# Run-end fetches, the last rows' buffer, count turns and floors moved inside a graph kernel

**Profiler page.** How to read it: one execution, slowest core, us unless ns; L and a number is a source line. 1 busy time by engine, 2 the same in 40 slices (tenths; PEclk the granted TensorE clock), 3 DMA queues, 4 the chain that set the end, 5 groups by cost and what they waited for, 6 DMA issues and landing times. The chain is left out here.

```text
span 825.7 us, 14465 instructions
## 1 busy us (share of the span) xinstructions
PE 728.0 (88%) x4709; PEld 636.4 (77%) x4710; DVE 589.0 (71%) x1187; ACT 448.1 (54%) x713; POOL 168.8 (20%) x154
## 2 busy tenths in 40 slices
PE   5677699999889999779989986999999999999995
PEld 4455499989789989557868875789977899778985
DVE  6699988887978887537968975674557654676444
ACT  0466476775366775318858863355352635434551
POOL 9000077772258872400000000000000000000000
PEclk9999989999699999579999998999999999999999
DMA  7863126655226665223000000201112012010100
GB/s 118 199 162 140 52 65 148 146 140 129 64 71 150 150 146 126 63 75 154 2 1 1 1 1 1 102 2 52 55 49 102 0 51 102 8 43 0 51 0 16
DMA packets 69523, 60.56 MB, mean 73 GB/s; under 512 B 11157, under 2 KB 63526, under 8 KB 69102
## 3 DMA queue, kind: packets, MB, share of 16 engines
q1 hardware_dynamic: 58604, 41.43, 17.8%
q10 hardware_dynamic: 1404, 10.91, 4.7%
q0 software_dynamic: 9472, 7.67, 4.3%
HBM read 37.70 MB, written 22.16 MB: 72 GB/s over the span
## 5 line engine op out<-in xcount | busy, mean ns | idle before, releaser
L853 PE MATMUL psum<-src_hot,parts 125*128 125x312 f32 (+1 forms) x920 | 145.7, 314 | 14.6 <-DVE running L1137 12.8
L853 PEld LDWEIGHTS psum<-src_hot,parts 125*128 125x128 f32 x920 | 135.1, 191 | 18.8 <-DVE running L1137 10.4
L1137 DVE TENSOR_TENSOR_SCAN running<-keep_all,running,psum 128x625 f32<-128x625 f32 (+1 forms) x64 | 96.8, 1512 | 28.0 <-PE psum L863 18.1
L1062 POOL DMA_INDIRECT res<-pooled_rows,src_index x50 | 66.6, 1332 | 113.7 <-issue 97.9
L2027 DVE TENSOR_TENSOR hidden_lo<-hidden_row,hidden_hi 128x640 fp32r<-128x640 f32 x48 | 39.6, 824 | 67.4 <-ACT hidden_row L1946 67.4
L1128 DVE TENSOR_SCALAR src_hot<-src_all,node_col 125x626 fp32r (+1 forms) x163 | 82.4, 565 | 5.9 <-PE psum L853 5.5
L1946 ACT ACTIVATE hidden_hi<-psum,b_strong 128x640 fp32r<-128x640 f32 x48 | 38.2, 795 | 86.5 <-PE psum L1734 85.6
L981 ACT COPY rows<-psum 125x640 f32<-125x640 f32 x66 | 45.0, 682 | 62.9 <-PE psum L863 59.1
L1734 PE MATMUL psum<-w_hi,hidden_hi 128*128 128x256 f32 x240 | 70.6, 294 | 7.5 <-DVE hidden_lo L2027 7.5
L1062 POOL DMA_INDIRECT got<-pooled_rows,src_index x50 | 66.3, 1326 | 18.2 <-issue 13.4
L474 PE MATMUL psum<-onehot,dst_hot 125*125 125x500 bf16 x185 | 57.0, 399 | 13.6 <-DVE onehot L562 12.5
(11 more groups left out here) (293 smaller groups left out, 1581.1 us busy)
## 6 DMA issues: line engine op xcount, KB each, us to landing
max_rows<-rows SPq DMA_DIRECT2D x66, 280.0 KB
w_raw<-in_L_gnn_strong_W SPq DMA_DIRECT2D x24, 512.0 KB, 4.2
keep_all<-keep_row ACTq DMA_DIRECT2D x1, 5156.2 KB
src_all<-src_row ACTq DMA_DIRECT2D x1, 5035.4 KB
w_raw<-in_L_gnn_weak_W SPq DMA_DIRECT2D x6, 512.0 KB, 4.1
max_rows<-rows SPq DMA_DIRECT2D x66, 32.5 KB
b_weak<-in_L_gnn_weak_b SPq DMA_DIRECT2D x1, 1500.0 KB
res<-pooled_rows,src_index POOLq DMA_INDIRECT x50
```

What stands on the lines that cost most here:

```text
L853: last = nc.tensor.matmul(messages(n, hi)[:, lo:hi], parts[:, part, s, :], src_hot[:, h % 2, s, lo:hi], start=k == 0, stop=k == 2 * T - 1)
L1062: pool.indirect_dma_start(out=got[q % 2][:, j, :], out_offset=None, in_=g.pooled_rows[layer], in_offset=bass.IndirectOffsetOnAxis(ap=g.src ...
L1137: nc.vector.tensor_tensor_scan(running[:, n % 2, :], g.keep_all[:, ds(group * N, N)], taken(n), 0.0 if first else running[:, (n + 1) % 2, ...
```

**Old kernel.**

| what | value |
| --- | --- |
| median of 3 runs | 826.74 us (824.68 to 835.94) |
| the profiled execution: its time, its span | 827.53 us, 825.7 us |
| busy in the span: PE, DVE, ACT, POOL | 88%, 71%, 54%, 20% |
| mean granted TensorE clock | 0.954 |
| DMA traffic | 60.56 MB, mean 73 GB/s |
| `adjacency` ends, first matmul of `sage` | 101 us to 103.1 us |
| layer 1: first scan, last scan ends, first matmul of layer 2 | 111.4 us, 208.1 us, 229.8 us |
| layer 2: last scan ends, first matmul with the counts (L913) | 331.6 us, 353.8 us |

**Computes.**

```python
def _sage_pool_layer(x, src, dst, Wp, bp, Ws, Wn, b):
    h_pool = jax.nn.relu(x @ Wp.T + bp)
    msg = jnp.take(h_pool, src, axis=0)
    agg = jax.ops.segment_max(msg, dst, num_segments=N)
    deg = jax.ops.segment_sum(jnp.ones((src.shape[0],), x.dtype), dst, num_segments=N)
    h_neigh = jnp.where(deg[:, None] > 0, agg, jnp.zeros_like(agg))
    return x @ Ws.T + h_neigh @ Wn.T + b
...
x = _layernorm(x + _L0_gnn_ref(x, src, dst, ...))   # two SAGE layers, relu between
x = _layernorm(x + _L1_gnn_ref(x, edge_index))      # sum over edges: a matmul with the count matrix
x = _layernorm(x + _L2_gnn_ref(x, edge_index, ...)) # three attention layers: use log(count)
x = _layernorm(x + _L3_gnn_ref(x, edge_index, ...)) # experts: use counts divided by the degree
```

**Change tried.** Six things move. POOL waits, tile by tile, for the stores that hold that tile's run ends (the number is worked out from the degrees and read into a register), so that four tiles are fetched during the loop. The last group's rows go to a buffer of their own, `got[1]`. Each layer end goes tile by tile on PE and ACT, the next layer's pooled rows with it. The counts are turned by a matmul with a diagonal that holds 1 / degree, after the layers; before, by transposes within the first layer end and a scaling pass in the second. The floors of the counts stand in five loop steps, logarithms and score columns in others. And rows 10,000 and up of `max_rows` are written with zeros once, from a cleared `res`, in `adjacency`, whose SP waits for it. The diff, cut to its core:

```diff
@@ adjacency, sync
                 sp.dma_start(g.pooled_rows[0].rearrange("(t p) f -> p t f", p=P), pool_n[:, :, :]).then_inc(g.pooled_stored, 16)
+                sp.wait_ge(res_cleared, 1)
+                later = g.max_rows[E // 2 // N * N:E, :].rearrange("(g p j) f -> p g (j f)", p=P, j=T)
+                sp.dma_start(later, g.res[:, :, :].rearrange("p t f -> p (t f)").unsqueeze(1).broadcast_to([P, E // N - E // 2 // N, T * D])).then_inc(g.later_cleared, 16)
                 sp.wait_ge(g.pooled_stored, 16)
+                sp.wait_ge(g.later_cleared, 16)
@@ adjacency, gpsimd
+                pool.memset(g.res[:, :, :], 0.0).then_inc(res_cleared, 1)
@@ sage
+    FLOORED = ((0, 3), (0, 5), (0, 7), (1, 3), (1, 5))
+        def rows_of(n):
+            return rows[:, n % 2, :, :] if n < GROUPS - 1 else got[1][:, :, :]
@@ sage, tensor
+                def turn_count(s):
+                    pe.wait_ge(diag_ready, 1)
+                    if s:
+                        pe.wait_ge(count_ready, s)
+                    for d in range(T):
+                        last = nc.tensor.matmul(g.wide(5)[0:P, d * P:(d + 1) * P], g.count_t[:, d, s * P:(s + 1) * P], diag[:, d, :],
+                                                start=d in (0, T - 1), stop=True, skip_group_check=True)
+                    last.then_inc(count_turned, 1)
...
                     for n in range(GROUPS - LAG, GROUPS):
                         turn(n, n)
+                    add_self(layer, 0)
+                    add_self(layer, 1)
+                    pe.wait_ge(rows_copied, base + GROUPS - 1)
+                    turn_agg(layer, 0)
+                    turn_agg(layer, 1)
+                    add_self(layer, 2)
+                    add_neighbours(layer, 0)
+                    add_self(layer, 3)
+                    add_neighbours(layer, 1)
+                    turn_agg(layer, 2)
+                    turn_agg(layer, 3)
+                    if layer == 0:
+                        ask_pooled(0)
+                    add_neighbours(layer, 2)
...
                     pe.wait_ge(rows_copied, base + GROUPS)
+                    add_self(layer, 4)
                     if layer == 0:
-                        turn_counts()
+                        ask_pooled(2)
+                        ask_pooled(3)
                     else:
-                        spread_degree()
-                    for t in range(T):
-                        add_self(layer, t)
...
+                        turn_count(0)
+                        turn_count(1)
+                    turn_agg(layer, 4)
+                    add_neighbours(layer, 4)
+                    if layer == 0:
+                        ask_pooled(4)
@@ after the layers
-                for _ in range(8):
+                for _ in range(6):
                     nc.tensor.matmul(g.bank(7)[0:P, 0:WIDE], g.ident_bf[0:P, 0:P], some, start=True, stop=True)
...
-                for _ in range(4):
-                    nc.tensor.matmul(g.bank(7)[0:P, 0:WIDE], g.ident_bf[0:P, 0:P], some, start=True, stop=True)
+                for s in range(2, T):
+                    turn_count(s)
@@ sage, scalar
-                        wait_past(act, rows_stored[n % 2], (pair + stores(layer, n % 2)) * 32)
-                        nc.scalar.copy(rows[:, n % 2, :, :].rearrange("p j f -> p (j f)"), turned_rows(n)).then_inc(rows_copied, 1)
+                        if n < GROUPS - 1:
+                            wait_past(act, rows_stored[n % 2], (pair + stores(layer, n % 2)) * 32)
+                        nc.scalar.copy(rows_of(n).rearrange("p j f -> p (j f)"), turned_rows(n)).then_inc(rows_copied, 1)
...
+                        if layer and GROUPS - LAST <= n < GROUPS - LAST + T:
+                            take_logarithm(n - (GROUPS - LAST))
@@ after the layers: copies of the turned counts between the two square roots
+                    for s in ((2, 3), (4,))[k]:
+                        copy_count(s)
@@ sage, gpsimd
-                    for parity in range(2):
-                        pool.wait_ge(rows_stored[parity], 32 * stores(layer + 1, parity))
                     if layer:
                         pool.wait_ge(agg_turned, T * layer)
                     for t in range(T):
+                        if t < T - 1:
+                            both = pool.value_load(waits_i[0:1, 0, t:t + 1], min_val=64, max_val=32 * PAIRS)
+                            pool.wait_ge(rows_stored[0], both + 32 * stores(layer, 0))
+                            pool.sem_inc(row_seen, 1)
+                            pool.wait_ge(rows_stored[1], both + 32 * stores(layer, 1))
...
+                        else:
+                            for parity in range(2):
+                                pool.wait_ge(rows_stored[parity], 32 * stores(layer + 1, parity))
+                            pool.wait_ge(last_stored, 1 + 32 * (layer + 1))
                         pool.indirect_dma_start(out=agg_n[:, t, :], out_offset=None, in_=g.max_rows,
                                                 in_offset=bass.IndirectOffsetOnAxis(ap=g.run_end[:, t:t + 1], axis=0)).then_inc(agg_fetched[t], 16)
@@ sage, vector, in each loop step
+                        if isinstance(group, int) and (layer, n) in FLOORED:
+                            floor_count(FLOORED.index((layer, n)), places)
+                        if layer and n in (AHEAD - 2, AHEAD - 1):
+                            score_weights(1, n - (AHEAD - 2), att_prod, places)
```

More of the change, by code:

```diff
@@ L149, in build @@
         g.zero_row_stored = sem("zero_row_stored")
+        g.later_cleared = sem("later_cleared")
         g.dve_chain = sem("dve_chain")
@@ L281, in adjacency @@
         packed_ready = sem("packed_ready")
+        res_cleared = sem("res_cleared")
         zero_ready = sem("zero_ready")
@@ L619, in sage @@
     SPRAY = 112
-    TURN_BANKS = (5, 6, 7)
+    TURN_BANKS = (6, 7, 6, 7, 7)
+    PAIRS = GROUPS // 2
     assert GROUPS * N == E and (GROUPS - AHEAD - LAST) % TURN == 0
@@ L640, in sage @@
         last_place = sb("last_place", [P, T])
+        bounds_i = sb("bounds_i", [1, PAIRS - 1], I32)
+        bounds = sb("bounds", [1, PAIRS - 1])
+        passed = sb("passed", [1, T - 1, PAIRS - 1])
+        pairs = sb("pairs", [1, T - 1])
+        waits_i = sb("waits_i", [1, 2, T - 1], I32)
         agg_n = g.xb
@@ L645, in sage @@
         att_prod = g.x_t[:, 1, 0:2 * HID].rearrange("p (k f) -> p k f", k=2)
+        att_prod_late = agg_t[:, :, :].rearrange("p t q -> p (t q)")[:, 0:2 * HID].rearrange("p (k f) -> p k f", k=2)
+        diag = g.x_t[0:P, 1, :].rearrange("p (t q) -> p t q", t=T)
         count_floored = sem("count_floored")
@@ L662, in sage @@
         run_end_ready = sem("run_end_ready")
+        bounds_ready = sem("bounds_ready")
+        waits_ready = sem("waits_ready")
+        last_stored = sem("last_stored")
+        diag_ready = sem("diag_ready")
         pooled_n = sem("pooled_n")
@@ L703, in agg_turned_at @@
         def agg_turned_at(t):
-            return g.bank(TURN_BANKS[t % 3])[:, 0:P]
+            return g.bank(TURN_BANKS[t])[:, 0:P]
         def wait_past(eng, semaphore, value):
@@ L753, in stores @@
         def stores(layer, parity):
-            return layer * ((GROUPS + 1 - parity) // 2)
+            return layer * PAIRS
         with nc.Block() as block:
@@ L760, in _, with ask_pooled, turn_agg @@
                 by_runs = pe.value_load(g.is_sorted[0:1, 0:1], min_val=0, max_val=1)
[L762 to L772, removed]
-                    for t in range(T):
-                        last = nc.tensor.transpose(g.wide(6)[0:P, t * P:(t + 1) * P], g.recip_deg[:, t:t + 1].broadcast_to([P, P]),
-                                                   g.ident[0:P, 0:P])
-                    last.then_inc(degree_spread, 1)
+                def turn_count(s):
[6 more added lines that the diff above has]
+                    last.then_inc(count_turned, 1)
+                def ask_pooled(t):
+                    pe.wait_ge(x_t_ready, t + 1)
+                    nc.tensor.matmul(next_pooled(t), g.x_t[:, 0, t * P:(t + 1) * P], g.w_sage[:, 3, :],
+                                     start=False, stop=True, skip_group_check=True).then_inc(pooled_n, 1)
+                def turn_agg(layer, t):
+                    pe.wait_ge(agg_fetched[t], 16 * (layer + 1))
+                    nc.tensor.transpose(agg_turned_at(t), agg_n[:, t, :], g.ident[0:P, 0:P]).then_inc(agg_turned, 1)
                 def add_self(layer, t):
@@ L825, in any_order @@
                         add_neighbours(layer, t)
+                    if layer:
+                        turn_count(0)
+                        turn_count(1)
                 def sorted_runs(layer):
@@ L829, in sorted_runs @@
                     if layer:
[L830 to L833, removed]
                         pe.wait_ge(parts_ready, T)
@@ L873, in sorted_runs @@
                         turn(n, n)
+                    add_self(layer, 0)
[13 more added lines that the diff above has]
```

(152 more changed lines are left out.)

15 lines of the change are left out of this document (5 added, 10 removed).

**After the run.** The edit cost 4.6% of the run time.

The changed kernel took 866.6 us (median of 4 runs, 860.24 to 870.36), the kernel before 830.66 us beside it (824.68 to 835.94): ratio 1.0458, 95% interval 1.0395 to 1.052, so slower by over 4%. The profiled execution took 860.24 us with a span of 858.5 us, 32.8 us above the 825.7 us of before.

A forecast was written before the change was run, and what follows sets the result against it. The kernel was taken as a chain of adjacency, two SAGE layers and the rest, with layer ends pure latency. 826.7 us - 12 (left of 18.5 gained) + 24 for the late adjacency gave about 839 us, range 814 to 852.

The forecast's parts named there:

- The late start: End of adjacency: waiting for the clearing of 5.44 MB makes it end 20 to 34 us late, likeliest about 24.
- the half of the five engines' speed that seemed unused: Beside the broadcast in adjacency: the clearing fills it while all 16 engines move 205 GB/s, done at about 122 us.
- the slow case of the forecast: Clearing overlaps nothing, adjacency lasts to 136 us, 34 us late: 849 us in all; chance of slower 0.41.
- Five engines: Clearing from 125 partitions goes to the broadcast's same five of 16 engines: 43 us more on them at 126 GB/s.
- The layer ends: Two SAGE layer ends: four fetches go out during the loop, 6.0 and 8.6 us less, perhaps 2 us more per end.
- the restart at a lower clock: The idle TensorE restarts at a lower clock, costing about 2 us.
- The work in the loop steps: Floor passes, cut into tiles, stand in loop steps on a nearly full DVE: about 4 us more.
- The four passes of about 1.8 us: Floors that cost nothing beside the fetches: one pass takes 1.79 us, four such passes move into loop steps.

**Why the prediction was wrong.**

The measured time, 866.6 us, lies above the forecast 839 us and above its range, 814 to 852 us. The main cause of the slowdown was named: the clearing of 5.44 MB of `max_rows`, whose wait holds the end of the first stage. Put alone into the kernel before, it delayed the first matmul of the SAGE stage from 103.1 to 136.2 us and took the span from 825.7 to 859.0 us, as much as the whole change lost (858.5 us). Its size was wrong, other terms were too, and the experts, which lost 9.0 us, were not in the sum at all.

- **The late start, forecast 24 us, measured 32.6: the failed step.** I let the clearing overlap with the broadcast and fill the half of the five engines' speed that seemed unused while all 16 moved 205 GB/s. It filled nothing. In that stretch the DMA share was 0.96, so hardly any engine's time lay idle. The clearing's first packet moved at about 91 us, when the broadcast was through, and then it took its full time: 5.44 MB at 129 to 130 GB/s are 42 us. Its last packet moved at 134.1 us, and the first matmul came at 135.7. That was the slow case of the forecast (136 us). With it the sum would have been about 847 us; the rest of the miss is in the loop steps and in the experts, below. The trace of before had a warning in SP's waits: a store of 312.5 KB, issued at 26.34 us on the queue that the clearing uses, was waited for during 66.2 us. I read how busy the DMA engines were and not how long a small transfer beside the broadcast took.
- **Five engines: right.** In the changed kernel the share stood at 0.32 of 16 engines, 5.1, with the clearing alone in flight; written from 128 partitions it reached 1.03 and 356 GB/s, and the first matmul came at 109.9 us instead of 135.7. The Trainium skill, "DMA: Bandwidth & Descriptors", section "Why a DMA increments its semaphore by 16 and not by 1", has the number of engines follow the largest divisor up to 16 of the outermost dimension. Both shares, 0.32 and 1.03, agree with that.
- **Why nothing overlapped.** From 50 to 85 us the broadcast's queue moved 125 packets, 4.50 MB, and SP's queue 114 packets, 0.06 MB: the engines took turns, and a 512-byte packet of the small store stood against one of 41,250 bytes each time. So the store took 66 us; its last 470 packets or so went within 5 us, once the broadcast was through. The Trainium skill, "DMA: Bandwidth & Descriptors", section "Queues, rings and completion order", says that an engine takes turns between the queues it has work for. The counts, 125 and 114, agree with that. The clearing came behind the store on SP's queue, and the SP instruction that issues it lasted 60.84 us, until 86.72 us. Written from 128 partitions it was held in the same way: the instruction lasted 61.84 us, although eleven engines were idle from 50 to 80 us. With the wait moved into the loop the SAGE stage started at 102.6 us, as before the change, so the broadcast kept its pace. That the slow store ahead of it is what held SP's instruction fits these rows but is not shown, as no run put the clearing ahead of the store or on another queue. Even with turns of its own the clearing would have got little beside the broadcast: from the packet sizes, 2,560 bytes against 41,250, I estimate 6% of the five engines' bytes.
- **The layer ends, forecast 16.5 us less after the restart at a lower clock, measured 14.9 (6.6 and 8.4): near, and in part by luck.** The fetches went as meant: four of five went out during the loop, and the fifth followed the last store. But the clock did not restart lower in the second end, as I had it; it stayed at 1.00, where the kernel before was at 0.50. In a second execution of the changed kernel it did fall to 0.50 there, from 374 to 390 us, and that end took 20.5 us. So of the 8.4 us about 5.1 came with the clock, and about 3.3 are left when it is low as before.
- **The work in the loop steps, forecast 4 us, measured 8.7 (2.9 and 5.8).** The DVE had too little slack for it: five floors and two score steps, taken out of the steps, brought the loops from 98.0 and 101.6 us to 94.9 and 94.9. The four passes of about 1.8 us that I counted became five times four small instructions, 1.8 us a step (0.46, 0.29, 0.49 and 0.59 in one of them), 9 us for five steps, and the two score steps of 1.4 us were missing from my sum altogether.
- **Not in the forecast:** 1.5 us ahead of the first scan; 4.2 us less in counts and attention, where before the TensorE clock was at 0.68 from 366 to 380 us and now at 1.00 from 395 to 410; and 9.0 us more in the experts.

The second layer end, first in the kernel before and then in the changed one; before, the clock fell to 0.50 (1.2 GHz) at 334 us, within a gap of 1.42 us in PE's work:

```profile
334.00:354.00 20.00, 16.40 (x49) 11.24 (x50) 12.27 (x27) 7.31 (x10) 8.53 (x5) 0.50 0.13 35
```

```profile
366.43:381.80 15.37, 12.33 (x72) 9.51 (x71) 10.51 (x31) 7.19 (x14) 1.19 (x1) 1.00 0.28 79
```

The experts run the same code as before. In all five traces with the new layer ends they took 320.7 to 322.2 us, in all three with the old ones 313.1 to 313.2. In the changed kernel, the granted clock was 0.51, the 1.2 GHz level, from 774 to 790 us, and ahead of it PE had stood still for 2.28 us until `gate_t` was copied; in the matching place of the kernel before it stood still for 0.68 us and kept its clock. The next two fences show this, the changed kernel's stretches and PE's timeline, then PE's timeline before:

```profile
754.00:774.00 20.00, 17.98 (x90) 15.14 (x89) 17.32 (x42) 11.31 (x26) 0.00 (x0) 1.00 0.00 0
774.00:790.00 16.00, 15.35 (x49) 12.34 (x50) 5.23 (x10) 5.49 (x7) 0.00 (x0) 0.51 0.00 0
```

```profile
774.65 2.06 PE L1955 MATMUL psum<-b_strong,gate_t 8*125 x4 [2.28 <-DVE gate_t L2102]
```

```profile
749.15 1.12 PE L1874 MATMUL psum<-b_strong,gate_t 8*125 x4 [0.68 <-DVE gate_t L2021]
```

In that layer the kernel before had its slow stretch at the layer's start (clock 0.62 from 729 to 733 us), and PE, slowed there, did not run as far ahead of the DVE. That an early start at full clock makes the later gap is argued from these lines and not tested; what in the new layer ends moves it is open.

In the profiled execution, then, 32.6 + 1.5 + 8.7 - 14.9 - 4.2 + 9.0 are the 32.8 us that were lost (the terms are rounded). All but the late start add up to 0.2 us, so the rest of the change gained nothing there. With the zeros written from 128 partitions the change still took 841.2 us against 827.2 (ratio 1.0169, 1.009 to 1.0249); a kernel with no clearing at all was not tried.

**What to carry to other kernels.**

Before a transfer is put on a queue beside a long one, look up how long a small transfer already there takes to land, and afterwards how long the instruction that issues the new one lasts: here 312.5 KB took 66 us, and the next issue 60.84 us. That, and not the engines' unused speed, set the end of what followed. A fill of many rows is better written from 128 partitions than from 125: here the first matmul came 25.8 us earlier. A wait for it does not belong at the end of a stage, but moving the wait is not enough when other stores use the same queue: they landed behind the fill, and the loop took 11.8 us more. Work moved out of an idle stretch into a loop is free only if the engine that gets it has slack in each of those steps.

**What the runs showed of the hardware.**

While a broadcast in packets of 41,250 bytes ran, SP's queue got 114 packets of 512 bytes through in 35 us beside 125 of the broadcast's queue. An SP instruction that issues 5.44 MB lasted 60.84 us behind that, where the store ahead of it took 0.29 us to issue. With the clearing spread over all engines, eleven of 16 lay idle from 50 to 80 us (shares 0.29 to 0.32) while that instruction was under way from 25.64 to 87.48 us; it then moved at up to 356 GB/s in a stretch of 10 us. Two executions of the same changed kernel had the second layer end at a granted clock of 1.00 and, for 16 us, of 0.50, 15.4 and 20.5 us.
